# A two-layer cross-attention and expert kernel on one core: 13 filler products at the start, the front ordered by batch half, zero rows written by transfers, a compact values tile, and a two-operand edge test

### What does this kernel compute?

```python
x = x + tanh(g_xattn[0]) * L0_xattn(layernorm(x), ctx)    # 16 heads of 8; head h sees context rows h, h+16, ...
x = x + tanh(g_ffn[0])   * L0_ffn(layernorm(x))           # 8 experts, each takes its 64 best of 512 tokens
x = x + tanh(g_xattn[1]) * L1_xattn(layernorm(x), ctx)    # 16 heads of 8, every head sees all 512 context rows
x = x + tanh(g_ffn[1])   * L1_ffn(layernorm(x))           # 16 experts, each token goes to its best one, + a shared expert
```

### What was edited?

The order in which things change, by engine:

- DVE first sets a tile `quiet` of 128 x 512 bf16 zeros (`zeros_bf` is now its first 128 columns).
- PE first runs 13 products of zeros by `quiet`, before it waits for any load. Then it takes `keys0(0)`, turned tiles 0 and 1, `keys0(1)`, queries 0 and 1, turned tiles 2 and 3, and after the scores of batch 0 the values of batch 0 and 1 between and behind the scores of batch 1. The bias row comes behind them.
- DVE masks the keys of batch 0 between the normed tiles of the halves. `bvcol`, the ones column of `va0` and the masked values of batch 0 follow the second score tile.
- ACT copies and completes queries by halves; its tanh of the gates stands behind them.
- POOL's three large memsets and the one of `zeros_bf` go. `va1` has 9 columns for a head in place of 32 and needs only its ones.
- SP writes zeros from `quiet` to rows 72 to 103 of `kpack` (32 rows of 32 KB, in pieces of 1 KB) behind its loads, and waits for that before the ones; and to rows 72 to 95 of `qpack` (24 rows of 32 KB) behind the loads of `kpack` and `fc1_ps`. PE waits for `qpack_zero` at its first `scores`.
- `atleast` is a tensor_tensor with `edge` broadcast in place of a tensor_scalar.

```diff
         iota_bf = sb("iota_bf", [P, CAP0], BF16)
-        zeros_bf = sb("zeros_bf", [P, P], BF16)
+        quiet = sb("quiet", [P, T], BF16)
+        zeros_bf = quiet[:, 0:P]
         bvcol = sb("bvcol", [P, 2, P])
...
         k3 = at(2048, 1536, "p (k s) -> p k s", BF16, k=3)
-        va1 = sb("va1", [P, NB * KC, H, 32])
+        va1_flat = sb("va1_flat", [P, 3328])[:]
+        va1 = va1_flat[:, 0:NB * KC * H * (DH + 1)].rearrange("p (c h w) -> p c h w", c=NB * KC, h=H)
         q1 = ctxT_sb[:, 0:T]
...
             sp.dma_start(shD_sb[:], shD).then_inc(L["sh"], 16)
-            sp.wait_ge(S["kpack_zero"], 1)
+            sp.wait_ge(S["quiet_set"], 1)
+            sp.dma_start(kpack[NROW:KROWS, :, :].rearrange("p h s -> p (h s)").rearrange("p (n t) -> p n t", t=T),
+                         quiet[NROW:KROWS, :].unsqueeze(1).to_broadcast([KROWS - NROW, H * NB * SK // T, T]))\
+                .then_inc(S["kpack_zero"], 16)
+            sp.wait_ge(S["kpack_zero"], 16)
             for j in range(GH):
...
+            sp.wait_ge(S["fc1_ps"], PR0)
+            sp.dma_start(qpack[NROW:MROW, :, :, :].rearrange("p b h t -> p (b h t)").rearrange("p (n t) -> p n t", t=T),
+                         quiet[NROW:MROW, :].unsqueeze(1).to_broadcast([MROW - NROW, NB * H * SQ // T, T]))\
+                .then_inc(S["qpack_zero"], 16)
             sp.wait_ge(S["pv1_ps"], UNITS)
...
             pool.dma_start(b2_sb[:], b2).then_inc(L["b2"], 16)
-            pool.memset(minus_half[:], -0.5).then_inc(S["half_set"], 1)
-            pool.memset(zeros_bf[:], 0.0).then_inc(S["half_set"], 1)
+            gc = [0]
+            def link(ins):
+                gc[0] += 1
+                ins.then_inc(S["gchain"], 1)
+                pool.wait_ge(S["gchain"], gc[0])
+            link(pool.memset(minus_half[:], -0.5))
             pool.memset(top[:], 0.0).then_inc(S["top_zero"], 1)
-            pool.wait_ge(S["half_set"], 1)
...
             pool.wait_ge(S["k0_sb"], 1)
-            pool.memset(va1[:], 0.0).then_inc(S["va1_zero"], 1)
-            pool.wait_ge(S["va1_zero"], 1)
-            pool.memset(va1[:, :, :, DH:DH + 1], 1.0).then_inc(S["va1_zero"], 1)
-            pool.wait_ge(S["va1_zero"], 2)
-            pool.memset(late[ZROW:P, :], 0.0).then_inc(S["kpack_zero"], 1)
-            pool.wait_ge(S["kpack_zero"], 1)
+            pool.memset(va1[:, :, :, DH:DH + 1], 1.0).then_inc(S["va1_ones"], 1)
             residual_bias(0, x_sb)
...
                     .then_inc(S["b2w_sb"], 1)
-            pool.wait_ge(S["fc1_ps"], PR0)
-            pool.wait_ge(S["b2w_sb"], PR0)
-            pool.memset(fc1T_sb[ZROW:MROW, :, :], 0.0).then_inc(S["qpack_zero"], 1)
-            pool.wait_ge(S["qpack_zero"], 1)
             for i in (0, 2):
...
             pool.wait_ge(S["scr_out_b"], 16 * DH)
-            pool.wait_ge(S["qpack_zero"], 1)
+            pool.wait_ge(S["fc1_ps"], PR0)
             for n, (i, j) in enumerate(TERMS):
...
+            pe.wait_ge(S["quiet_set"], 1)
+            for _ in range(13):
+                mm(bank[:, 7, 0:T], zeros_bf, quiet[:])
+            pe.wait_ge(L["w0"], 16)
+            pe.wait_ge(L["ctx"], 16)
+            keys0(0)
             pe.wait_ge(L["const"], 16)
...
             normed0_turned(1)
-            pe.wait_ge(L["w0"], 16)
-            pe.wait_ge(L["ctx"], 16)
-            keys0(0)
+            pe.wait_ge(L["ctx_b"], 16)
+            keys0(1)
+            queries0(0)
+            queries0(1)
             normed0_turned(2)
             normed0_turned(3)
-            queries0(0)
-            queries0(1)
-            pe.wait_ge(L["ctx_b"], 16)
-            keys0(1)
             scores0(0)
...
+            def values0(b):
+                for c in range(b * KC, (b + 1) * KC):
+                    mm(bank[:, 2 + b, (c % KC) * P:(c % KC + 1) * P], ctxT_sb[:, c * P:(c + 1) * P],
+                       w0_sb[:, 2, :]).then_inc(S["v0_ps"], 1)
             scores0(2)
+            values0(0)
             scores0(3)
+            values0(1)
             pe.wait_ge(S["bvcol_set"], 2)
...
             mm(bank[:, 0, 0:D], const_sb[0:1, K_ONE:K_ONE + P], rows_sb[0:1, 0, :], start=False).then_inc(S["bias0_ps"], 1)
-            for c in range(NB * KC):
-                mm(bank[:, 2 + c // KC, (c % KC) * P:(c % KC + 1) * P], ctxT_sb[:, c * P:(c + 1) * P],
-                   w0_sb[:, 2, :]).then_inc(S["v0_ps"], 1)
...
             pe.wait_ge(L["selq"], 16)
-            pe.wait_ge(S["half_set"], 2)
             keep_running(28, 7)
...
                     pe.wait_ge(S["qpack_sb"], H)
+                if n == 0:
+                    pe.wait_ge(S["qpack_zero"], 16)
                 if j == 0:
...
                 for j in range(GH):
-                    ins = mm(bank[32 * j:32 * j + 32, 6, 0:SQ], va1[:, b * KC + kc, g * GH + j, :],
+                    ins = mm(bank[32 * j:32 * j + DH + 1, 6, 0:SQ], va1[:, b * KC + kc, g * GH + j, :],
                              probs1[:, (u % 2) * GH + j, kc, :], start=kc == 0, stop=kc == KC - 1)
...
             act.dma_start(w0_sb[:], w0).then_inc(L["w0"], 16)
-            act.wait_ge(L["gates"], 16)
-            act.activation(tanhg[:], gates_sb[:], ACT.Tanh).then_inc(S["tanh_done"], 1)
...
             act.wait_ge(L["small"], 16)
-            copies("nT0_ps", "nT0_sb", lambda i: normedT[0][:, i, :], lambda i: bank[:, 4 + i, 0:P])
-            for i in range(NT):
-                act.wait_ge(S["q0_ps"], i + 1)
-                act.activation(q0T[:, i, :], bank[:, 2 + i % 2, 0:P], ACT.Identity, bias=vec(V_BQ)).then_inc(S["q0_sb"], 1)
+            for half in ((0, 1), (2, 3)):
+                for i in half:
+                    act.wait_ge(S["nT0_ps"], i + 1)
+                    act.copy(normedT[0][:, i, :], bank[:, 4 + i, 0:P]).then_inc(S["nT0_sb"], 1)
+                for i in half:
+                    act.wait_ge(S["q0_ps"], i + 1)
+                    act.activation(q0T[:, i, :], bank[:, 2 + i % 2, 0:P], ACT.Identity, bias=vec(V_BQ)).then_inc(S["q0_sb"], 1)
+            act.wait_ge(L["gates"], 16)
+            act.activation(tanhg[:], gates_sb[:], ACT.Tanh).then_inc(S["tanh_done"], 1)
             for i in range(NT):
...
                 act.copy(k3[:, 1, b * SK:(b + 1) * SK], k1r[:, b * SK:(b + 1) * SK]).then_inc(S["k1_mid"], 1)
-            act.wait_ge(S["va1_zero"], 2)
+            act.wait_ge(S["va1_ones"], 1)
             for c in range(NB * KC):
...
                     .then_inc(S["q1_sb"], 1)
-            act.wait_ge(S["qpack_zero"], 1)
+            act.wait_ge(S["fc1_ps"], PR0)
...
+            dve.memset(quiet[:], 0.0).then_inc(S["quiet_set"], 1)
             dve.wait_ge(L["x"], 16)
...
                 ln_stats(0, i, x_sb[:, i, :])
-            for i in range(NT):
-                ln_apply(0, i)
-            dve.wait_ge(L["const"], 16)
             he = const_sb[:, K_HE:K_HE + H]
             hs = const_sb[:, K_HS:K_HS + H]
-            dve.tensor_copy(va0[:, :, :, DH:DH + 1],
-                            hs.unsqueeze(1).unsqueeze(3).to_broadcast([P, NB * KC, H, 1]))
-            dve.wait_ge(L["small"], 16)
-            for b in range(NB):
+            def masked_keys(b):
...
-            for l, v in ((0, V_BV), (1, V_BV1)):
-                dve.tensor_copy(bvcol[:, l, :], vec(v).to_broadcast([P, P])).then_inc(S["bvcol_set"], 1)
+            for i in (0, 1):
+                ln_apply(0, i)
+            dve.wait_ge(L["const"], 16)
+            dve.wait_ge(L["small"], 16)
+            masked_keys(0)
+            for i in (2, 3):
+                ln_apply(0, i)
+            masked_keys(1)
             def masked_v(b):
...
                     .then_inc(S["shift0"], 1)
-                if i >= 2:
-                    masked_v(i - 2)
+                if i == 1:
+                    for l, v in ((0, V_BV), (1, V_BV1)):
+                        dve.tensor_copy(bvcol[:, l, :], vec(v).to_broadcast([P, P])).then_inc(S["bvcol_set"], 1)
+                    dve.tensor_copy(va0[:, :, :, DH:DH + 1],
+                                    hs.unsqueeze(1).unsqueeze(3).to_broadcast([P, NB * KC, H, 1]))
+                    masked_v(0)
+                if i == 3:
+                    masked_v(1)
             for i in range(NT):
...
             link(dve.tensor_reduce(edge[:], pairmax[:], AX_X, ALU.min))
-            link(dve.tensor_scalar(atleast[:], scoreT, edge[:], None, ALU.is_ge))
+            link(dve.tensor_tensor(atleast[:], scoreT, edge[:].to_broadcast([HE, HT]), ALU.is_ge))
             dve.scalar_tensor_tensor(out=gradeT[:], in0=scoreT, scalar=edge[:], in1=atleast[:],
```

14 lines of the change are left out of this document (4 added, 10 removed).

### What does the profiler show before the change?

How to read it: one execution, slowest core, us unless ns; L and a number is a source line. 1 busy time by engine, 2 the same in 40 slices (tenths; PEclk the granted TensorE clock), 3 DMA queues, 4 the chain that set the end, 5 groups by cost and what they waited for, 6 DMA issues and landing times.

```text
span 181.8 us, 3378 instructions
## 1 busy us (share of the span) xinstructions
PE 155.2 (85%) x1245; PEld 104.9 (58%) x1250; DVE 109.9 (60%) x296; ACT 85.8 (47%) x148; POOL 64.0 (35%) x95
## 2 busy tenths in 40 slices
PE   0599995798999998987979999989876866799994
PEld 0257873744599875744434444436435634499994
DVE  1579777796734377999977888862415795001032
ACT  2133726432084017569777787788710456201020
POOL 6489924896392521699300000000204541000000
PEclk9999999699999999999999999999999799999999
DMA  6999900015787670012510000000023000000002
GB/s 161 393 336 422 392 26 2 0 45 130 173 177 168 187 285 0 4 43 45 70 20 0 0 0 4 0 0 4 0 78 157 0 2 2 4 0 0 4 0 65
DMA packets 4294, 15.43 MB, mean 85 GB/s; under 512 B 948, under 2 KB 1844, under 8 KB 3492
## 3 DMA queue, kind: packets, MB, share of 16 engines
q1 hardware_dynamic: 2980, 11.66, 20.5%
q10 hardware_dynamic: 576, 2.44, 4.0%
q0 software_dynamic: 720, 1.09, 2.9%
HBM read 13.94 MB, written 1.25 MB: 84 GB/s over the span
## 4 chain that ended last, share of the span: by engine, by line
PE 63%; DVE 14%; POOL 8%; issue 6%; DMA 5%; ACT 3%; POOLq 0%; ACTq 0%
PE bank L483 58%; PE bank L487 5%; DMA fc1T_sb<-q_rows 3%; POOL fc1T_sb L462 2%; POOL q_rows L457 2%; DVE top L1250 2%; DVE k L1252 2%; DMA x_sb<-in_x 2%; DVE stats L1168 2%; POOL rstd L372 1%; POOL xb L391 1%; DVE normed L1173 1%; DVE meanvar L1169 1%; DVE res_b L1224 1%; DVE mx L1363 1%
## 5 line engine op out<-in xcount | busy, mean ns | idle before, releaser
L1363 DVE TENSOR_REDUCE mx<-bank 128x1 f32<-128x512 f32 x64 | 41.9, 688 | 6.4 <-PE bank L483 6.0
L1098 ACT ACTIVATE arena<-bank 128x1024 f32<-128x1024 f32 x32 | 32.1, 1025 | 9.4 <-PE bank L483 8.9
L483 PE MATMUL bank<-kpack,fc1T_sb 72*128 72x512 bf16 x64 | 22.7, 383 | 1.7 <-DMA fc1T_sb<-q_rows 1.0
L368 POOL TENSOR_SCALAR rstd<-meanvar 128x2 f32<-128x2 f32 x10 | 2.2, 223 | 60.9 <-DVE meanvar L1169 60.9
L483 PE MATMUL bank<-fc1T_sb,kpack 104*128 104x256 bf16 x128 | 19.3, 272 | 0.1
L483 PE MATMUL bank<-arena,va 128*32 128x256 f32 x256 | 18.6, 387 | 0.5 <-ACT outT L1092 0.5
L483 PEld LDWEIGHTS bank<-fc1T_sb,kpack 104*128 104x128 bf16 x128 | 12.0, 97 | 6.2 <-issue 1.6
L483 PEld LDWEIGHTS bank<-kpack,fc1T_sb 72*128 72x128 bf16 x64 | 6.1, 97 | 12.2 <-issue 5.4
L487 PE MATMUL bank<-const_sb,normed 128*128 128x128 f32 x16 | 4.3, 339 | 9.6 <-DVE normed L1173 9.6
L483 PE MATMUL bank<-selq_bf,zeros_bf 128*128 128x512 bf16 (+1 forms) x44 | 10.2, 372 | 2.0 <-issue 1.8
L483 PE MATMUL bank<-normedT,shGU_sb 128*128 128x256 f32 (+1 forms) x24 | 9.3, 533 | 1.4 <-issue 1.4
(11 more groups left out here) (231 smaller groups left out, 310.6 us busy)
## 6 DMA issues: line engine op xcount, KB each, us to landing
kpack<-k_parts SPq DMA_DIRECT2D x3, 768.0 KB
fc1T_sb<-in_fc1T SPq DMA_DIRECT2D x1, 2048.0 KB, 12.2
fc_sb<-in_fc SPq DMA_DIRECT2D x1, 2048.0 KB, 16.5
fc_sb<-in_gateup ACTq DMA_DIRECT2D x2, 1024.0 KB, 6.5
arena<-in_down SPq DMA_DIRECT2D x1, 1024.0 KB, 4.8
k_parts<-arena SPq DMA_DIRECT2D x8, 96.0 KB, 2.2
fc1T_sb<-q_rows POOLq DMA_DIRECT2D x9, 64.0 KB, 2.9
ctxT_sb<-in_ctxT SPq DMA_DIRECT2D x2, 256.0 KB, 4.6
```

What stands on the lines that cost most here:

```text
L368: pool.tensor_scalar(rstd[:, k, i:i + 2].unsqueeze(2), meanvar[:, k, i:i + 2, 1:2], EPS, None, ALU.add)\
L483: return pe.matmul(o, lhsT, rhs, start=start, stop=stop, **k)
L1098: act.activation(probs1[:, n % (2 * GH), :, :], bank[:, 2 + 2 * (n % 2):4 + 2 * (n % 2), :], ACT.Exp, scale=SCALE)\
L1363: dve.tensor_reduce(mx1[:, b * 2 + qt, g * GH + j:g * GH + j + 1], bank[:, r, :], AX_X, ALU.max)\
```

### How fast was the old version?

| | us |
|---|---|
| median of 3 runs | 185.22 (184.26 to 187.03) |
| the profiled execution | 183.6 |
| its span, first to last instruction | 181.8 |
| PE busy in it | 155.2 (85%) |
| DVE, ACT, POOL busy | 109.9, 85.8, 64.0 |

### Faster or slower?

New time over old: 0.9936, so faster.

| | before | after |
|---|---|---|
| median of 16 runs each, us | 184.95 (183.13 to 187.03) | 183.62 (182.76 to 186.75) |
| ratio after / before | | 0.9936, 95% interval 0.9909 to 0.9963 |
| the profiled execution, its span | 183.6, 181.8 | 183.0, 181.1 |

A gain of 0.6% by the ratio. The interval is 0.5% wide, so these runs tell much smaller changes than the 3.7 us that the prediction took for their limit. One source shows in the profiles: PE's products reach full speed at another moment in each.

What follows compares the result with a forecast made beforehand. PE held 63% of the chain of waits, DVE 14%, POOL 8%. Front -0.4, edge test -0.2 and nine columns -0.1 gave -0.7; with 0.3 for the median, 185.2 - 1.0 = 184.2, range 182.3 to 186.4.

Steps and rivals of the forecast that it cites:

- Front, -0.4: Start to first turned probabilities: fillers and earlier keys gain, table load and bias row take some back; 0.4 us earlier.
- a case of -0.7: Front, if the clock rises after 3.0 us of work: fillers end at 5.5, front 0.7 us earlier.
- one of +0.2: Front, if all 13 fillers run at the low clock and end at 6.8: front 0.2 us later.
- Edge test, -0.2: At `atleast`: new form saves 0.8 us on DVE, but PE's fillers before the use leave 0.2 to take.
- Rival 1: Edge test: DVE waits for POOL's whole operation, `atleast` ends 0.3 us later than before; 184.7, chance 0.25.
- POOL's memsets, 0: Front and later: `bvcol`'s copies are no longer held up, but PE did not wait for them; 0 us.
- Zeros by transfer, 0: `kpack` and `qpack`: zeros land before PE needs them; 0 us, +4 if such transfers move three times slower.
- Nine columns, -0.1: Weight loads of `va1`: shorter loads, exposed in some 24 groups, at most 0.6 us; 0.1 taken.
- Median, -0.3: Kernel start: median lies 1.6 above the profiled execution; fillers take the clock's rise off the chain, estimated 0.3 us.
- rival 2: Front: fillers hold keys until 6.8, clock rises near 8, front 0.9 later; with blocked edge test 186.4, chance 0.18.
- Rival 3: Table load not held (front -2.0), low stretch off the fillers (-0.8), weight loads 0.6: 181.8, chance 0.12.
- Rival 4: Late transfers of 1 KB pieces delay `kpack`, or PE's four groups stop running side by side; 189 and above, chance 0.05.

Runs made afterwards that it cites:

- run 1: Changed kernel with the tanh of the gates put back ahead of ACT's copies of the turned tiles; median 182.98, ratio 0.9938 to the kernel before.
- run 2: Changed kernel with the two bias row products ahead of the values of batch 1; median 183.34, ratio 0.9943 to the kernel before.
- run 5: Kernel before with only DVE's memset of a zero tile and the 13 fillers added; 182.37 against 185.08, ratio 0.9859.
- run 6: Kernel before with only va1 of 9 columns a head and POOL's shorter memset of it; 189.09 against 185.08, ratio 1.0134.
- run 7: Changed kernel with POOL's subtraction of 128 x 512 put behind a wait for gradeT; 183.62 in one run.
- run 9: Changed kernel with the old front order, keeping fillers, transfers of zeros, nine columns and new edge test; median 182.21, ratio 0.9890 to the kernel before.
- run 3: Changed kernel with both the tanh first on ACT and the bias row ahead of the values of batch 1; median 182.79, ratio 0.9936.

### Why was the prediction right, and where not?

The forecast was 184.2 on a median of 185.22; the change takes 183.62, and the median of before, with 16 runs, is 184.95. So -1.33 where -1.0 was predicted, and within the range. By the profiled executions -0.6 where the sum said -0.7. That the sum fits so well is in part luck: the 0.2 of the edge test did not come, and 0.2 more from the nine columns and 0.2 from the query rows made up for it.

- **Front, -0.4.** Measured -0.38 at the turned probabilities. Each part stood where it was put: fillers to 5.99 (5.5 predicted), keys 5.87 (5.9), table load 7.19 (7.0), scores 0 at 9.84 (9.7), the wait of 0.45 for the bias (0.42). The number is partly luck as well: -0.4 was set between a case of -0.7 and one of +0.2, and it was the first case that came, with scores 0 0.14 later than in its sum and 0.48 in place of 0.35 given back from there on. The experiments price them: table load 1.0 (predicted as 1.3 taken from the gain), bias row 0.4 (0.35), fillers 1.2.
- **What the fillers are worth.** Predicted 0.9 for the first keys at full clock; 1.2 to 1.4 measured for the front. That they alone would beat the whole change, since the new order costs 0.8 net of its gain, was not said, though the terms for it stood in the text.
- **Edge test, -0.2.** The one term that did not come. The front's gain shrank here from 0.35 to 0.19. Rival 1 had the mechanism, and the runs with POOL held show it; what it lacked is that the old form was held as well. The change of form is worth 0 beside POOL (`atleast` ended 0.28 behind POOL's operation, 0.14 before) and costs 0.07 without. The rest of the loss is the turned score at the low clock, 0.2, a term that the sum did not have: it looked for the low stretch on the fillers and the values only. Whether the turned score meets that stretch is a matter of the run: it took 0.59 or 0.60 in the profiles of runs 1, 2, 5, 6, 7 and 9, and 0.39 in run 3 and in the kernel before.
- **POOL's memsets, 0.** Right for this change, where the copies take 0.35 and PE does not wait for them. As a statement on the memsets it was too weak: with the nine columns and without the transfers of zeros the meeting cost 3.8 in the profile, with the low clock behind it (of 4.0 by the medians and 2.5 by the ratio, part of which is a later full speed). Here two parts of the change belong together.
- **Zeros by transfer, 0.** Right: the zeros of `kpack` had landed by 29.8 (30.6 and some 2 to land, at the latest, predicted); PE waits neither for `kpack` at 70.78 nor for the zeros of `qpack`.
- **Nine columns, -0.1.** Measured -0.28; the 0.6 was the bound.
- **Not in the sum:** the wait for the query rows. From POOL's first issue (82.98) to the product at 92.95 it took 0.2 less than before (83.21 to 93.36). It varies from run to run, 9.0 to 10.3 in the profiles, with no edit on it.
- **Median, -0.3.** -0.7 measured (1.33 less 0.6), within what the interval of the ratio leaves open (0.5 either way). The cause given was a start that no longer hangs on the clock. It is not shown, and at most half right: with 13 fillers the keys still wait when the clock comes late, as the first run shows.
- **Rivals 2 to 4.** The late clock of rival 2 does occur, in the profile of run 1, and cost its start 0.8, but the change as a whole did not come out slower. Rival 1 gave 184.7; its held edge test came, without its loss of 0.3, as the old form had been held too. Rival 3's free table load was made by hand and gave 1.0 in the front. Rival 4 did not occur.
